# Order of the first steps and grouping of matmuls in a three-layer interaction kernel

**Trace summary.** The page is one execution under the profiler, slowest core; times in us unless marked ns, Lnnn a source line. Parts: engine busy times, 40 slices in busy tenths (PEclk is TensorE's granted clock), DMA queues, the critical chain, the costliest instruction groups (busy, mean ns, idle before and its releaser), DMA issues.

```text
span 2737.3 us, 51711 instructions
## 1 busy us (share of the span) xinstructions
PE 2626.0 (96%) x17732; PEld 2607.2 (95%) x17732; DVE 1967.9 (72%) x2729; ACT 1534.2 (56%) x2286; POOL 2150.8 (79%) x1376
## 2 busy tenths in 40 slices
PE   0699999999999999999999999999999999999998
PEld 0689999999999999999999999999999999999996
DVE  3467777777777777777777777777777777777772
ACT  4355555555555555555655555555555555555552
POOL 5588888877888888877888888887877877777771
PEclk9899999999999999999999999999999999999999
DMA  4354444444444444434434444444443444444340
GB/s 158 105 145 124 111 134 121 117 126 131 124 127 126 126 117 129 124 112 126 143 110 134 122 117 128 123 120 119 136 130 116 126 125 110 133 120 117 101 110 23
DMA packets 330961, 331.47 MB, mean 121 GB/s; under 512 B 197154, under 2 KB 222882, under 8 KB 330595
## 3 DMA queue, kind: packets, MB, share of 16 engines
q1 hardware_dynamic: 324559, 325.48, 41.0%
q0 software_dynamic: 4992, 2.57, 0.7%
q10 hardware_dynamic: 1152, 0.13, 0.0%
HBM read 307.07 MB, written 20.97 MB: 120 GB/s over the span
## 4 chain that ended last, share of the span: by engine, by line
PE 91%; POOL 3%; issue 3%; DMA 1%; DVE 1%; ACT 0%; SPq 0%; ACTq 0%; POOLq 0%; DVEq 0%
PE acc_A L813 28%; PE acc_C L813 28%; PE acc_C L815 13%; PE acc_A L815 13%; PE acc_B L813 6%; PE acc_B L815 3%; POOL z_low L475 2%; POOL x_gathered L459 1%; DMA x_shifted<-x_transposed_dram 0%; PE acc_B L840 0%; PE acc_C L835 0%; PE x_spread L835 0%; DVE z_full L687 0%; ACT z_high L528 0%; DMA hidden_repeated<-hidden_dram_B 0%
## 5 line engine op out<-in xcount | busy, mean ns | idle before, releaser
L475 POOL TENSOR_TENSOR z_low<-z_full,z_high 128x768 fp32r<-128x768 f32 (+3 forms) x1216 | 2001.6, 1674 | 516.7 <-ACT z_high L528 511.5
L528 ACT ACTIVATE z_high<-z_full 128x768 fp32r<-128x768 f32 (+3 forms) x1216 | 937.4, 776 | 650.6 <-PE acc_A L815 223.5
L813 PE MATMUL acc_C<-weights,z_high 128*128 128x400 f32 (+1 forms) x3996 | 1179.7, 363 | 18.4 <-DVE pooled L750 10.3
L813 PE MATMUL acc_A<-weights,z_high 128*128 128x400 f32 x3968 | 1169.7, 363 | 7.8 <-POOL z_low L475 6.8
L815 PE MATMUL acc_C<-weights,z_low 128*128 128x200 f32 (+1 forms) x3996 | 1019.4, 255 | 0.0
L815 PE MATMUL acc_A<-weights,z_low 128*128 128x200 f32 x3968 | 1010.4, 255 | 0.0
L708 DVE TENSOR_TENSOR z_full<-x_spread,hidden_repeated 128x768 f32<-128x768 f32 x896 | 824.1, 948 | 203.6 <-issue 178.8
L813 PEld LDWEIGHTS acc_C<-weights,z_high 128*128 128x128 f32 (+1 forms) x3996 | 751.5, 188 | 19.4 <-DVE pooled L750 10.5
L815 PEld LDWEIGHTS acc_C<-weights,z_low 128*128 128x128 f32 (+1 forms) x3996 | 764.5, 191 | 0.0
L815 PEld LDWEIGHTS acc_A<-weights,z_low 128*128 128x128 f32 x3968 | 757.2, 191 | 0.0
L813 PEld LDWEIGHTS acc_A<-weights,z_high 128*128 128x128 f32 x3968 | 744.2, 188 | 10.8 <-ACT z_high L528 6.2
(11 more groups left out here) (79 smaller groups left out, 572.4 us busy)
## 6 DMA issues: line engine op xcount, KB each, us to landing
hidden_repeated<-hidden_dram_B SPq DMA_DIRECT2D x320, 240.0 KB
hidden_repeated<-hidden_dram_A SPq DMA_DIRECT2D x320, 240.0 KB
x_shifted<-x_transposed_dram SPq DMA_DIRECT2D x62, 819.0 KB
x_repeated<-x_transposed_dram SPq DMA_DIRECT2D x128, 360.0 KB
hidden_dram_B<-hidden_transposed SPq DMA_DIRECT2D x256, 32.0 KB
hidden_dram_A<-hidden_transposed SPq DMA_DIRECT2D x256, 32.0 KB
x_repeated<-x_transposed_dram SPq DMA_DIRECT2D x128, 60.0 KB
x_three_times<-x_transposed_dram SPq DMA_DIRECT2D x62, 117.0 KB
```

Of the source, the lines that this page charges most:

```text
L475: pool.tensor_tensor(zl[0:k, s, 0:n, :], full_of(*key)[0:k, 0:n, :], zh[0:k, s, 0:n, :].bitcast(f32), ALU.subtract).then_inc(low_pool, 1)
L528: act.activation(zh[0:k, s, 0:n, :], full_of(*key)[0:k, 0:n, :], ACT.Copy).then_inc(zh_done, 1)
L813: pe.matmul(acc[acc_of(kind, i)][:, e, 0:2 * UNITS], high, weights[0:k_high, w, :], start=(q == 0 and u == 0), stop=False)
```

**Timings so far.**

| what | before |
|---|---|
| median of 3 runs | 2738.77 us (2738.09 to 2738.95) |
| profiled execution, its own time | 2739.09 us |
| its span | 2737.3 us |
| TensorE matmul busy | 2626.0 us (96%) |
| TensorE weight load busy | 2607.2 us (95%) |
| GpSimd busy | 2150.8 us (79%) |
| VectorE busy | 1967.9 us (72%) |
| ScalarE busy | 1534.2 us (56%) |
| chain of waits, share of TensorE | 91% |

**Task.**

```python
hidden = x                                   # (512, 39, 32)
for i in range(3):
    z = einsum('bmd,bnd->bmnd', x, hidden).reshape(B, -1, D)
    cur = relu(einsum('bcd,co->bod', z, Ws[i]) + bs[i][None, :, None])   # 200 outputs
    if i != 2:
        hidden, direct = cur[:, :100, :], cur[:, 100:, :]
    else:
        direct = cur
    finals.append(direct)
z = sum(concatenate(finals, axis=1), axis=-1)
h = relu(concatenate([z, dense_ctx], axis=1) @ W_top1 + b_top1)
h = relu(h @ W_top2 + b_top2)
y = h @ W_top3
```

**Modification.** The loads of x for block 3 are issued with those of blocks 0 to 2, ahead of the loop; the one for block 0 is cut in three, each part with a semaphore of its own. The 16 stores of a transposed x go out four at a time, each four after a pair load of C (or of A). The evacuation of B's block 0 moves from step -2 to step -1, that of A's block 0 from step 0 to step 1, and block 0's hidden store is shared by the queues of SyncE and ScalarE. TensorE runs 24 matmuls whose result is not used before its first granule. In every granule all matmuls of the high part come before the first of the low part, and the wait for the low part stands between them. In the tower the second layer goes by input part, with a wait for each.

```diff
@@ -36,6 +36,7 @@
 W_CHUNKS = (2 * LT + W_CHUNK - 1) // W_CHUNK
 W1_CHUNKS = (LT + W_CHUNK - 1) // W_CHUNK
 W0_FREES = 7
+WARM = 24
 W0_PARTS = ((0, W_CHUNK), (W_CHUNK, T0))
 
 DVE_LOW = {12, 14, 16, 18, 20, 22}
@@ -86,7 +87,8 @@
     return PER_CHUNK * (c - 1) - 2 + f // 3, (4, 12, 20)[f % 3]
 
 
-EARLY_EVAC = {("B", -3): (-2, QB), ("B", -2): (0, QB), ("B", -1): (0, QB + 2)}
+EARLY_EVAC = {("B", -3): (-1, QB), ("B", -2): (0, QB), ("B", -1): (0, QB + 2), ("A", 0): (1, QB + 2)}
+SHARED_STORE = ("B", -AHEAD)
 EARLY_USER = {("B", -1): ("B", -3), ("B", 0): ("B", -2), ("C", 1): ("B", 0)}
 EARLY_ACC = {("B", -3): "B", ("B", -2): "C", ("B", -1): "B", ("B", 0): "C"}
 
@@ -226,6 +228,7 @@
         x_turned = sem("x_turned")
         x_stored = sem("x_stored")
         xs_loaded = [sem(f"xs_loaded{n}") for n in range(AHEAD)]
+        first_loaded = [sem(f"first_loaded{q}") for q in range(QB)]
         a3_loaded = [sem(f"a3_loaded{n}") for n in range(AHEAD)]
         xb_loaded = {k: sem(f"xb_loaded_{k}") for k in "AC"}
         x_spread = sem("x_spread_done")
@@ -281,6 +284,10 @@
             return [bass.AP(dst.tensor, dst[at:at + 1, 0:1, 32 * pb:32 * pb + 1].offset,
                             [[COLS, 32], [P, DB], [32 * COLS, 4], [1, 32]]) for pb in range(4)]
 
+        def hidden_quarters(kind, i, quarters):
+            rows = store_hidden_rows(hidden_dram[kind], block_of(kind, i))
+            return [(rows[pb], hidden_t[32 * pb:32 * pb + 32, :, :, :]) for pb in quarters]
+
         def x_quarters(n, quarters):
 
             views = []
@@ -311,10 +318,10 @@
                 sp.dma_start(stage[n % len(stage)][:, 0:t1 - t0, :], w12[:, t0:t1, :]).then_inc(stage_loaded[n], 16)
             sp.dma_start(ident[:, :], identity_in).then_inc(const_loaded, 16)
 
-            def store_x(n):
+            def store_x(n, quarters):
 
                 sp.wait_ge(x_turned, n + 1)
-                for dst, src in x_quarters(n, range(4) if n else range(2)):
+                for dst, src in x_quarters(n, quarters):
                     sp.dma_start(dst, src).then_inc(x_stored, 16)
 
             def load_shifted(i):
@@ -332,8 +339,12 @@
                 at = x2_dram[n:n + 1, 0:1, 0:1].offset
                 sp.dma_start(three[0:K0, :], bass.AP(x2_dram.tensor, at, [[COLS, F], [0, SPT], [1, COLS]])
                              ).then_inc(a3_loaded[n % AHEAD], 16)
-                sp.dma_start(shifted[0:K0, :, :].rearrange("p t c -> p (t c)"), bass.AP(x2_dram.tensor, at, [[COLS, F], [T0 * COLS, SPT], [1, T0 * COLS]])
-                             ).then_inc(xs_loaded[n % AHEAD], 16)
+                parts = [(q, TG * q, TG * q + granule_tiles("B", q)) for q in range(QB)] if n == 0 else [(QB, 0, T0)]
+                for q, t0, t1 in parts:
+                    sp.dma_start(shifted[0:K0, t0:t1, :].rearrange("p t c -> p (t c)"),
+                                 bass.AP(x2_dram.tensor, at + t0 * COLS,
+                                         [[COLS, F], [T0 * COLS, SPT], [1, (t1 - t0) * COLS]])
+                                 ).then_inc(first_loaded[q] if n == 0 else xs_loaded[n % AHEAD], 16)
 
             def repeat_x(kind, i):
 
@@ -361,8 +372,8 @@
                 if not exists(kind, i):
                     return
                 sp.wait_ge(hidden_turned, HIDDEN[kind, i])
-                for pb, dst in enumerate(store_hidden_rows(hidden_dram[kind], block_of(kind, i))):
-                    sp.dma_start(dst, hidden_t[32 * pb:32 * pb + 32, :, :, :]).then_inc(hidden_stored, 16)
+                for dst, src in hidden_quarters(kind, i, range(2 if (kind, i) == SHARED_STORE else 4)):
+                    sp.dma_start(dst, src).then_inc(hidden_stored, 16)
 
             def made(source, block):
 
@@ -410,33 +421,31 @@
                 sp.dma_start(hx[0:EX, :], bass.AP(first.tensor, first.offset, [[0, J], [COLS, 2 * G], [1, COLS]])
                              ).then_inc(hx_loaded, 16)
 
-            store_x(0)
-            for i in range(-AHEAD, 0):
+            store_x(0, range(2))
+            for i in range(-AHEAD, 1):
                 load_shifted(i)
             for i in range(-AHEAD, BLOCKS + 1):
                 repeat_x("A", i + 1)
                 load_pair("A", i, 4)
-                load_pair("C", i, 0)
                 for kind, j in EARLY_EVAC:
-                    if EARLY_EVAC[kind, j][0] == i:
+                    if kind == "B" and EARLY_EVAC[kind, j][0] == i:
                         store_hidden(kind, j)
-                if (i, 4) in TURNS:
-                    store_x(TURNS[i, 4])
-                if i + 1 >= 0:
+                for p in range(4):
+                    load_pair("C", i, p)
+                    if (i, 4) in TURNS:
+                        store_x(TURNS[i, 4], (p,))
+                if i >= 0:
                     load_shifted(i + 1)
-                for p in (1, 2, 3):
-                    load_pair("C", i, p)
                 if ("B", i) not in EARLY_EVAC:
                     store_hidden("B", i)
                 load_extra("C", i)
                 repeat_x("C", i + 1)
                 load_pair("C", i, 4)
-                load_pair("A", i + 1, 0)
-                for o in (14, 16):
-                    if (i, o) in TURNS:
-                        store_x(TURNS[i, o])
-                for p in (1, 2, 3):
+                for p in range(4):
                     load_pair("A", i + 1, p)
+                    for o in (14, 16):
+                        if (i, o) in TURNS:
+                            store_x(TURNS[i, o], (p,))
                 store_hidden("A", i)
                 load_extra("A", i + 1)
                 if i == BLOCKS - AHEAD:
@@ -584,12 +593,16 @@
             act.wait_ge(ones_ready, 3)
             for i in range(-AHEAD - 1, BLOCKS + 2):
                 for o in range(OFFSETS):
-                    for kind, j in (("C", i - 1), ("B", i - 2), ("B", i - 1), ("B", i), ("A", i)):
+                    for kind, j in (("C", i - 1), ("B", i - 2), ("B", i - 1), ("B", i), ("A", i - 1), ("A", i)):
                         if evac_at(LOW_AT, kind, j) == (i, o):
                             copy_low(kind, j)
-                    for kind, j in (("B", i - 2), ("B", i - 1), ("B", i), ("A", i)):
+                    for kind, j in (("B", i - 2), ("B", i - 1), ("B", i), ("A", i - 1), ("A", i)):
                         if evac_at(TAKE_AT, kind, j) == (i, o):
                             take_hidden(kind, j)
+                            if (kind, j) == SHARED_STORE:
+                                act.wait_ge(hidden_turned, HIDDEN[kind, j])
+                                for dst, src in hidden_quarters(kind, j, range(2, 4)):
+                                    act.dma_start(dst, src).then_inc(hidden_stored, 16)
                     if (i, o) in DOUBLES:
                         double_fields(DOUBLES[i, o])
                     if o == QB - 1:
@@ -681,8 +694,11 @@
                     if q == 0:
 
                         dve.wait_ge(x_spread, SPREAD[kind, i, 0])
-                        b = block_of("B", i)
-                        dve.wait_ge(xs_loaded[b % AHEAD], 16 * (b // AHEAD + 1))
+                    b = block_of("B", i)
+                    if b == 0:
+                        dve.wait_ge(first_loaded[q], 16)
+                    elif q == 0:
+                        dve.wait_ge(xs_loaded[b % AHEAD], 16 * (b // AHEAD + (b % AHEAD > 0)))
                     shifted = x_homes.get((kind, i), (xs, a3))[0]
                     dve.tensor_tensor(zf[0:K0 + 1, s, 0:n, :], shifted[0:K0 + 1, TG * q:TG * q + n, :],
                                       xps[0:K0 + 1, 0, :].unsqueeze(1).to_broadcast([K0 + 1, n, COLS]),
@@ -787,6 +803,11 @@
         def _(pe):
             pe.wait_ge(const_loaded, 16)
 
+            pe.wait_ge(w_low, 2 + W_CHUNKS)
+            pe.wait_ge(x_stored, 16 * X_STORES)
+            for n in range(WARM):
+                pe.matmul(acc["A"][:, 0, 0:2 * UNITS], weights[:, n, 0:P], weights[:, n, :], start=True, stop=True)
+
             def granule(kind, i, q):
                 if q == 0:
 
@@ -799,21 +820,23 @@
                 key = kind, i, q
                 s = slot_of(*key)
 
+                last_q = q == LAST[kind]
+                tiles = tiles_of(kind, q)
+                halves = acc[acc_of(kind, i)]
                 pe.wait_ge(zh_done, Z[key])
+                for e in range(DB):
+                    for u, w, k_high, k_low in tiles:
+                        pe.matmul(halves[:, e, 0:2 * UNITS], zh[0:k_high, s, u, e * P:(e + 1) * P],
+                                  weights[0:k_high, w, :], start=(q == 0 and u == 0), stop=False)
                 if key in LOWP:
                     pe.wait_ge(low_pool, LOWP[key])
                 else:
                     pe.wait_ge(low_dve, LOWD[key])
-                last_q = q == LAST[kind]
-                tiles = tiles_of(kind, q)
                 for e in range(DB):
                     for u, w, k_high, k_low in tiles:
```

(23 more changed lines are left out.)

**Outcome.** New time over old: 0.9974, so close to no change.

| | before | after |
|---|---|---|
| median | 2740.63 us (2736.88 to 2744.23, 17 runs) | 2732.91 us (2730.53 to 2734.10, 17 runs) |
| ratio | | 0.9974, 95% interval 0.9967 to 0.9980 |
| span of the profiled execution | 2737.3 us | 2731.1 us |

What follows compares the result with a forecast made beforehand. TensorE was taken to bound the kernel between about 200 and 2600 us, with no change there. Gains of 10, 4, 4, 1 and 1 us, mostly in the head, summed to 20 us: 2718 us, range 2698 to 2734.

Steps and rivals of the forecast that it cites:

- The bulk is bound by TensorE and the grouping doesn't change it: Between about 200 and 2600 us: TensorE has no wait to remove; matmuls stay 0.20 and 0.09 us, so no change.
- The rival: Runs of 200-column matmuls can't hide weight loads: 5 ns more per pair, 44 us, total 2763; slower by over 0.2%: 0.12.
- The early load of block 3: In the head: VectorE's 9.81 us wait for this load goes, and all that follows comes some 10 us earlier.
- The moved evacuation of A's block 0: In the head: placed behind the next B products, it removes much of VectorE's 7.11 us wait at 125.81; gain 4 us.
- The stores four at a time: In the head: shorter runs of stores between loads gain 1 us.
- The unused matmuls: At TensorE's first work: run in idle time, they take the half-clock cold start upon themselves; gain 4 us.
- The tower's waits: At the very end: the last ReLU of each tower layer, 0.69 us, no longer stands alone; gain 1 us.

**Why the forecast sum of 20 us came out as 7.7.**

The main cause of the measured outcome is that two large terms of the head nearly cancel. The x load of block 3, issued early, gains: made alone in the kernel before it took 5.7 us off. The evacuation of A's block 0, moved behind the fourth turn of x, loses: put back to its old place it gave 6.2 us, and put two places earlier in VectorE's order, ahead of that turn, 7.3 us. The fourth turn of x is VectorE's transpose of gathered embeddings, which waits for the stores of the turn before it. With the evacuation put back the change is worth 13.5 us (ratio 0.9951), as it was made 7.7. If the parts simply add, 7.8 of the 13.5 us belong to neither of the two terms. Of these the profiles show 1.9 us in the tower and 2.8 us in the bulk; the rest was not told apart.

- **The bulk is bound by TensorE and the grouping doesn't change it.** Right in the sum: 9,555 matmuls in 1400 us against 9,542, and with alternating matmuls the changed kernel took 1.1 us more, the ranges overlapping. The two times in it were off: grouped, a 400-column matmul takes 0.183 us and a 200-column one 0.108, not 0.20 and 0.09. The rival, 5 ns more a pair and 2763 us, did not come. That there was no wait to remove was not quite so: before, TensorE waited 1.5 us in the bulk for the low part from GpSimd, and with the change not at all.
- **The early load of block 3, forecast 10 us.** The mechanism was right, and the size was too large. VectorE's 9.81 us wait for that load went, but TensorE's first matmul on block 3 came 6.9 us earlier with the change and 6.7 with the load moved alone. In between stands the evacuation of `acc_C`, for which TensorE still waited 4.07 and 3.30 us. Layer 1's block 4 came 9.5 us earlier with the change, and 5.4 with the load alone. What reached the end when it was done alone was 5.7 us.
- **The moved evacuation of A's block 0, forecast a gain of 4 us.** This is the step that failed. It looked at what VectorE waits for at the old place (7.11 us) and not at what stands ahead at the new one. There it is the fourth turn of x, which waits 8.18 us for stores. The evacuation came at 137.44 us instead of 125.81, and TensorE waited 11.31 us for `acc_A`. The forecast gain was not there either. The products that were to come first waited for their own load: with the evacuation moved ahead of the turn they began at 120.07 us and with it at its old place at 120.83, and the two kernels differ by 1.1 us, the ranges overlapping. The turn and everything behind it stood for 8.18 us, though TensorE had finished A's block 0 at 118.9 us. The Trainium skill, "PSUM — Partial Sum Buffer", section "Engine vs sequencer instructions", says that the queues of ScalarE, VectorE and GpSimdE are strict FIFO. This trace agrees, by those 8.18 us.
- **The stores four at a time, forecast 1 us.** They were taken for a gain only, but issued between loads of hidden fields, the 16 stores of the third turn are spread over 11.1 us of the queue instead of 7.4. So they ended at 132.93 us, and before at 133.08, though they began 3.8 us earlier. The waiting turn got nothing of the head's lead: it came at 134.26 us, before at 134.21, and at 127.49 in the kernel before with only the early load, where the stores go out in one run. With the fourth turn ten places later in VectorE's order, the changed kernel was 11.2 us faster. The bulk gained 2.8 us, which the forecast did not have. It is not from the grouping, and whether it is from the stores was not run.
- **The unused matmuls, forecast 4 us.** They did what was said of them at the first work: 1.33 us for the first six matmuls instead of 2.34. But after the next 3.10 us of idle time six matmuls took 2.17 us, so the clock was lost again. And the time saved stood in front of block 1's products, which waited 5.25 us for their load. Without them the changed kernel took 2.6 us less, the ranges overlapping: no gain is shown, where 4 us were forecast.
- **The tower's waits, forecast 1 us.** From the last evacuation to the end the profiles have 30.0 us before and 28.1 after, so 1.9 us. All six profiled kernels with the change have 28.1 or 28.2 there, and the kernel before with only the early load has 30.0.

**What to carry to other kernels.**

Before an operation is moved in an engine's order, read what stands in front of it at the new place and what that waits for: a wait that costs nothing where it is becomes a wait of whatever is put behind it. Spreading many small DMA issues between loads makes the loads earlier and the last store later; look at who waits for the last one. And a saving at the start of a chain with several waits is worth what is left of it at the last wait of that chain, so follow the lead from stage to stage.

**What the runs showed of the hardware.**

- The time of a high and low pair of float32r matmuls (400 and 200 columns, each with its own 128-column weight load) is 0.29 us in either order, but it divides differently: 0.20 and 0.09 to 0.10 alternating, 0.183 and 0.108 in runs of six. The Trainium skill, "TensorE: Matmul & The Clock Gate", section "LDWEIGHTS (loading the stationary operand)", gives the time of a weight load in ns as columns over 1.2, an estimate of 107 ns for these. The trace agrees with that by the 108 ns of a grouped 200-column matmul, which is more than its columns alone, an estimate of 83 ns at 2.4 GHz (200 / 2.4).
- The granted clock was lost in short idle stretches: after 24 matmuls at 59 to 66 us and real work to 71.4, 3.10 us of waiting were followed by six matmuls at 2.17 us, where six at full clock take 1.27. After the 11.31 us wait the mean granted clock was 0.61 in 136 to 145 us, a mix of its two levels, 1.2 and 2.4 GHz.
- The head varies from one execution to the next by the landing of the first x loads. In six kernels that are equal there but for the unused matmuls or the matmuls' order, B's block 1 was evacuated at 85.8 to 90.1 us; at these two ends block 1's products had waited 2.65 and 5.25 us for their load. So a difference of 2 or 3 us in one profile of this kernel says little, and what is said above rests on the medians and on waits longer than that.
